# A transformer block on eight cores: eight row buffers, attention's sums one by one, last outputs block by block, rows turned in two steps

## What was changed

It has four parts. The first rows get eight buffers, all loads of x are issued at once ahead of the weights, ScalarE does most evictions of the turned rows, and VectorE's order is written out. Attention's sums are issued one at a time between other work. The last unit's outputs are turned, evicted and added in four blocks (TensorE's turning of two of them stands ahead of the last product), and the turning of any other last output goes into the unit behind it. The second chunk's rows are turned in two steps, the first one earlier, and their sums are spread over six units instead of four.

```diff
-    xbuf = [at("xbuf", [128, 2048], F32, R1 + 8 * KB * k) for k in range(4)]
+    YL = [at("yl", [128, 512], BF16, 152 * KB + 1024 * b) for b in range(4)]
+    xbuf = [at("xbuf", [128, 2048], F32, (R1 if k < 4 else R3) + 8 * KB * (k % 4)) for k in range(8)]
...
     def issue_x(e, k, half):
-        if k >= 4:
-            e.wait_ge(a_xn, 2 * (k - 3))
...
# SyncE
-                for k in range(4):
+                for k in range(8):
                     issue_x(e, k, 0)
                 load_raw(UNITS[0])
                 load_raw(UNITS[1])
-                for k in range(4, 8):
-                    issue_x(e, k, 0)
...
+            if c == 0:
+                e.wait_ge(p_prod, 7 * (FA0 + 8))      # FA0 + 8: first unit behind the first eight of down
+                e.wait_ge(s_xn[0], 16 * 4)
+                e.wait_ge(s_xn[1], 16 * 4)
+                turn_rows(TX[1], 0, 512, 0)
+                turn_rows(TX[1], 4096, 0, 1024)
             load_last(UNITS[base + FZ0])
             load_last(UNITS[base + FZ0 + 1])
             if c == 0:
-                turn_rows()                            # all four
+                e.wait_ge(p_prod, 7 * FZ0)
+                turn_rows(X7, X1A * 4096, 0, 0)
+                turn_rows(X7, X2B * 4096, 512, 1024)
...
# GpSimd, behind all units
+        for b, (o, h) in enumerate(((0, 1), (1, 0), (0, 0), (1, 1))):
+            e.wait_ge(a_yt, 2 * un.i + b + 1)
+            rows = dy[un.c * CH + h * 512:un.c * CH + (h + 1) * 512, :].rearrange("(j p) cc -> p j cc", p=128)
+            e.dma_start(rows[:, :, un.op * 256 + o * 128:un.op * 256 + (o + 1) * 128],
+                        YL[b][:].rearrange("p (j cc) -> p j cc", j=4), accum_op=ALU.add).then_inc(s_yl, 16)
...
# TensorE, in a unit
-            if un.kind == "fz" and un.op > 0:
-                transposes(UNITS[u - 1])
+            if w is not None and w.kind == "fz":
+                transposes(w)
...
+            if un is UNITS[-1]:
+                last_tiles(un, 0)
+                last_tiles(un, 1)
             product(un, BF, diff, D6, S1, False)
...
# VectorE, in a unit (attn_sums was five operations at the end of units EF0 + 5 and EF0 + 8)
+            if k == EF0 + 6:
+                attn_sum(un.c, 0, SB)
+            if k == EF0 + 8:
+                attn_sum(un.c, 0, DAB)
+            if k == EF0 + 9:
+                attn_sum(un.c, 1, SB)
+                attn_sum(un.c, 1, SA)
+                attn_sum(un.c, 1, DAB)
+            if k == WO0:
+                attn_in_place(un.c)
             beside(un, 1)
...
+            if k == EF0 + 6:
+                attn_sum(un.c, 0, SA)
             beside(un, 4)
...
-            if un.kind == "fz" and un.c == 0 and 3 <= un.op <= 6:
-                if un.op == 3:
+            if un.kind == "fz" and un.c == 0 and 1 <= un.op <= 6:
+                if un.op == 1:
                     e.wait_ge(s_xt, 16 * 4)
-                sums(1, un.op - 3)
+                for n in (2 * un.op - 2, 2 * un.op - 1):
+                    sums(1, n // 3, n % 3)
...
# VectorE, ahead of the units
+        tile_stats(0)
...
+        tile_stats(5)
+        scale_of(4)
+        tile_sums(0)
+        tile_stats(6)
+        scale_of(5)
+        tile_stats(7)
+        scale_of(6)
+        tile_sums(1)
+        scale_of(7)
+        diffs(UNITS[0])
+        tile_sums(2)
+        evict_xnt(6)
         evict_xnt(7)
+        tile_sums(3)
```

More of the change, by code:

```diff
@@ L194, in build_program @@
     s_msk = sem("s_msk")
-    s_x = [sem(f"s_x{k}") for k in range(4)]
+    s_x = [sem(f"s_x{k}") for k in range(8)]
     s_x1 = [sem(f"s_x1{k}") for k in range(2)]
@@ L206, in build_program @@
     s_yx = sem("s_yx")
+    s_yl = sem("s_yl")
     s_y = [sem(f"s_y{k}") for k in range(2)]
@@ L252, in build_program @@
     FZ0 = PER - 8
+    FA0 = QKV + 2 * GP[0] + 8
     TILES = (0, 4, 1, 5, 2, 6, 3, 7)
@@ L329, in by8, with act_tiles, dve_tiles, turned @@
         return ap.rearrange("p (g i) -> p g i", i=8)
+    def act_tiles(i):
+        return 2 * (i + 1) if i < 6 else 12 + i - 5
+    def dve_tiles(i):
+        return max(0, i - 5)
+    def turned(i, h):
+        col = TILES[i] % 4 * 128
+        if TILES[i] < 4:
+            return view(X7, X1A * 4096 + col, [[512, 8], [1, 128]]) if h == 0 else view(TX[0], 4096 + col, [[512, 8], [1, 128]])
+        return view(TX[0], col, [[512, 8], [1, 128]]) if h == 0 else view(X7, X2B * 4096 + col, [[512, 8], [1, 128]])
     def issue_x(e, k, half):
-        if k >= 4:
-            e.wait_ge(a_xn, 2 * (k - 3))
         rows = TILES[k] * 128 + 64 * half
-        e.dma_start(xbuf[k % 4][64 * half:64 * half + 64, :], dx[rows:rows + 64, :]).then_inc(s_x[k % 4], 16)
+        e.dma_start(xbuf[k][64 * half:64 * half + 64, :], dx[rows:rows + 64, :]).then_inc(s_x[k], 16)
     def sync_program(e):
@@ L376, in load_last, with turn_rows @@
             e.dma_start(ST[k][:], scr[un.c, un.op]).then_inc(s_scr[k], 16)
[L378 to L385, removed]
+        def turn_rows(t, o, r, q):
+            e.dma_start_transpose(view(t, o, [[512, 8], [1, 512]]), xnd[r:r + 512, q:q + 1024]).then_inc(s_xt, 16)
         for c in range(NCH):
@@ L420, in sync_program @@
         for k in range(2):
-            e.wait_ge(s_y[k], 16 * 8 * NCH)
+            e.wait_ge(s_y[k], 16 * (8 * NCH - 1))
+        e.wait_ge(s_yl, 16 * 4)
         e.wait_ge(s_yx, 16 * 16)
@@ L502, in gpsimd_program @@
                     add_out(UNITS[base + k - 1])
-            add_out(UNITS[base + PER - 1])
+            if c + 1 < NCH:
+                add_out(UNITS[base + PER - 1])
+        un = UNITS[-1]
+        for b, (o, h) in enumerate(((0, 1), (1, 0), (0, 0), (1, 1))):
[3 more added lines that the diff above has]
+                        YL[b][:].rearrange("p (j cc) -> p j cc", j=4), accum_op=ALU.add).then_inc(s_yl, 16)
     def tensor_program(e):
@@ L606, in unit @@
                 if un.c == 0:
-                    e.wait_ge(a_xnt, 8)
-                    e.wait_ge(v_xnt, 8)
+                    e.wait_ge(a_xnt, act_tiles(7))
+                    e.wait_ge(v_xnt, dve_tiles(7))
                 else:
                     e.wait_ge(s_xt, 16 * 4)
-                e.wait_ge(v_xs, 12 * (un.c + 1))
+                e.wait_ge(v_xs, 12 * un.c + 10)
             first = un.kind == "wo" and un.op == 0
             if first:
-                e.wait_ge(v_at, 10 * un.c + 6)
+                e.wait_ge(v_at, 10 * un.c + 4)
             if un.kind in ("fa", "fz") and un.op == 0:
@@ L626, in unit @@
                 beside(un, 1)
+                if k == 0:
+                    e.wait_ge(v_xs, 12 * un.c + 11)
                 if w is not None:
@@ L629, in unit @@
                 if first:
-                    e.wait_ge(v_at, 10 * un.c + 7)
+                    e.wait_ge(v_at, 10 * un.c + 5)
                 product(un, BC, block, 3, SA, True)
@@ L633, in unit @@
                 if first:
-                    e.wait_ge(v_at, 10 * un.c + 10)
+                    e.wait_ge(v_at, 10 * un.c + 6)
+                if k == 0:
+                    e.wait_ge(v_xs, 12 * un.c + 12)
                 if w is not None:
@@ L646, in unit @@
             beside(un, 5)
-            if un.kind == "fz" and un.op > 0:
-                transposes(UNITS[u - 1])
+            if w is not None and w.kind == "fz":
+                transposes(w)
+            if first:
+                e.wait_ge(v_at, 10 * un.c + 8)
             e.wait_ge(a_sn, 3 * u + 3)
@@ L651, in unit, with last_tiles @@
             beside(un, 6)
+            if first:
+                e.wait_ge(v_at, 10 * un.c + 10)
+            if un is UNITS[-1]:
+                last_tiles(un, 0)
+                last_tiles(un, 1)
             product(un, BF, diff, D6, S1, False)
             beside(un, 7)
+        def last_tiles(un, b):
+            e.wait_ge(v_f, 4 * un.i + b + 1)
+            e.wait_ge(a_yt, 2 * un.i)
+            for j in range(4):
+                ins = e.transpose(sideb(b)[:, j * 128:(j + 1) * 128],
+                                  OT[un.op % 2][:, b * 512 + j * 128:b * 512 + (j + 1) * 128], eye_b[:])
+            ins.then_inc(p_tp, 1)
         def transposes(un):
@@ L666, in transposes, with factors @@
                 ins.then_inc(p_tp, 1)
[L668 to L673, removed]
+        def factors():
+            e.wait_ge(s_eye, 16)
+            e.wait_ge(s_scl, 48)
+            e.transpose(BA[0:128, 0:44], scl_stage[0:44, 0:128], eye_f[0:44, 0:44]).then_inc(p_scl, 1)
+            e.transpose(BB[0:128, 0:44], scl_stage[0:44, 128:256], eye_f[0:44, 0:44]).then_inc(p_scl, 1)
+            e.transpose(BC[0:128, 0:16], scl_stage[0:16, 256:384], eye_f[0:16, 0:16]).then_inc(p_scl, 1)
+        e.wait_ge(v_const, 4)
         for i in range(8):
+            if i == 3:
+                factors()
             for h in range(2):
@@ L679, in tensor_program @@
                 if i >= 2:
[L680 to L683, removed]
+                    e.wait_ge(a_xnt, act_tiles(i - 2))
                 for j in range(8):
```

(115 more changed lines are left out.)

## The computation

```python
xn = _layernorm(x)                      # x: (2, 8192, 2048), float32
y = x + attn(xn) + ffn(xn)

# attn: q, k, v = xn @ Wq.T, xn @ Wk.T, xn @ Wv.T; 16 heads of 128; rotary embedding;
#       the scores are among the 16 heads of one row:
scores = einsum('bshd,bstd->bsht', q, k) / sqrt(128)
attn = einsum('bsht,bstd->bshd', softmax(scores), v) @ Wo.T
# ffn: weights are 8-bit integers, W = (wq - 128) * scale, hidden size 5632
ffn = qlinear(silu(qlinear(xn, wq_gate)) * qlinear(xn, wq_up), wq_down)
```

## Baseline

| | |
|---|---|
| timed runs | 2548.34, 2554.38, 2954.93 us; median 2554.38 us |
| profiled execution | 2543.76 us, span 2542.2 us |
| TensorE busy | 2440.4 us (96%) |
| VectorE busy | 1623.1 us (64%) |
| ScalarE busy | 1055.0 us (42%) |
| mean DMA rate | 138 GB/s |
| chain that ended last | TensorE 90%, VectorE 3%, DMA 2%, SyncE's queue 2% |

### One profiled run, no edit

One profiled execution on the slowest core, in us unless ns is written; L12 is line 12 of the kernel. 1 busy time (PEld: TensorE's weight loads), 2 busy tenths in 40 slices (PEclk: granted clock), 3 DMA queues, 4 the chain that ended last, 5 costly groups with the idle time before them and its releaser, 6 DMA issues.

```text
span 2542.2 us, 35776 instructions; the slowest of 8 cores (2534.0 to 2542.2 us)
## 1 busy us (share of the span) xinstructions
PE 2440.4 (96%) x11876; PEld 1131.7 (45%) x11876; DVE 1623.1 (64%) x2106; ACT 1055.0 (42%) x1456; POOL 161.5 (6%) x241
## 2 busy tenths in 40 slices
PE   2899999999999999999999999999999999999997
PEld 1344444444444444444444444444444444444443
DVE  5666657765656765677775556677565666566674
ACT  3333445513454445443332234543245444544433
POOL 0000000000010001000110000000001000100012
PEclk9999999999999999999999999999999999999998
DMA  6344226544585448323982222464428422852268
GB/s 169 112 170 141 92 84 150 133 145 170 158 192 197 166 125 191 133 83 98 257 193 83 88 95 73 125 156 137 174 81 191 127 83 81 190 160 83 85 175 172
DMA packets 152419, 350.71 MB, mean 138 GB/s; under 512 B 92498, under 2 KB 108928, under 8 KB 122288
## 3 DMA queue, kind: packets, MB, share of 16 engines
q0 software_dynamic: 44080, 218.37, 31.1%
q1 hardware_dynamic: 107520, 125.86, 17.0%
q10 hardware_dynamic: 640, 4.19, 0.7%
HBM read 186.90 MB, written 88.08 MB: 108 GB/s over the span
## 4 chain that ended last, share of the span: by engine, by line
PE 90%; DVE 3%; DMA 2%; SPq 2%; issue 1%; ACT 1%; DVEq 0%; ACTq 0%; POOL 0%; POOLq 0%
PE p L536 88%; SPq L385 1%; DMA raw<-wq 1%; DMA y<-yt 1%; PE ps L573 1%; DVE wdf L708 0%; PE ps L589 0%; DMA st<-scr 0%; ACT xn_b L1161 0%; PE ps L665 0%; DVE bn L763 0%; DMA vt<-Vb 0%; DMA Qb<-att 0%; DVE wdf L710 0%; DVE actp L902 0%
## 5 line engine op out<-in xcount | busy, mean ns | idle before, releaser
L536 PE MATMUL p<-X,wdf 128*128 128x512 bf16 x5440 | 1212.1, 380 | 0.6 <-ACT snap L1032 0.6
L536 PEld LDWEIGHTS p<-X,wdf 128*128 128x128 bf16 x5440 | 528.9, 98 | 622.0 <-issue 4.4
L536 PE MATMUL p<-X,raw 128*128 128x512 bf16 x2176 | 497.4, 381 | 2.8 <-DVE X L783 2.8
L708 DVE TENSOR_TENSOR wdf<-raw 128x3072 bf16<-128x3072 bf16 (+1 forms) x200 | 344.0, 1720 | 77.1 <-DMA raw<-wd 48.9
L536 PE MATMUL p<-actp,wdf 128*128 128x512 bf16 x1716 | 380.5, 379 | 3.4 <-DVE wdf L708 2.3
L1032 ACT ACTIVATE snap<-p 128x512 f32<-128x512 f32 x200 | 119.4, 597 | 501.9 <-PE p L536 432.0
L536 PEld LDWEIGHTS p<-X,raw 128*128 128x128 bf16 x2176 | 212.2, 98 | 254.3 <-issue 7.2
L839 DVE TENSOR_TENSOR snap<-snap,p 128x512 f32<-128x512 f32 x200 | 137.4, 687 | 242.8 <-PE p L536 230.5
L976 ACT ACTIVATE raw<-raw,zp_t 128x2048 bf16<-128x2048 bf16 (+1 forms) x136 | 265.2, 1950 | 37.6 <-DVE wdf L710 37.3
L536 PEld LDWEIGHTS p<-actp,wdf 128*128 128x128 bf16 x1716 | 167.0, 98 | 203.9 <-issue 6.2
L710 DVE TENSOR_TENSOR wdf<-raw 128x2048 bf16<-128x2048 bf16 (+1 forms) x200 | 239.2, 1196 | 0.0
(11 more groups left out here) (116 smaller groups left out, 1438.0 us busy)
## 6 DMA issues: line engine op xcount, KB each, us to landing
raw<-wg POOLq DMA_DIRECT2D x44, 1024.0 KB, 5.1
raw<-wu POOLq DMA_DIRECT2D x44, 1024.0 KB, 5.0
scr<-st POOLq DMA_DIRECT2D x32, 1024.0 KB, 8.8
raw<-wd POOLq DMA_DIRECT2D x32, 896.0 KB, 9.6
raw<-wq SPq DMA_DIRECT2D x16, 1024.0 KB, 6.0
raw<-wk SPq DMA_DIRECT2D x16, 1024.0 KB, 5.4
raw<-wv SPq DMA_DIRECT2D x16, 1024.0 KB, 5.7
raw<-wo SPq DMA_DIRECT2D x16, 1024.0 KB, 5.6
```

The lines of the kernel that those rows point to most:

```text
L536: ins = e.matmul(bank, weights(un, k, j), operand(un, name, j), start=(first and j == 0), stop=(j == un.nj - 1), skip_group_check=True)
L708: e.tensor_tensor(view(df, 0, [[n, 3], [1, n]]), view(raw, 0, [[n, 3], [1, n]]), view(raw, 3 * n, [[0, 3], [1, n]]), ALU.subtract).then_in ...
```

## Expected

TensorE was taken to bound the kernel nearly everywhere, leaving roughly 100 us of idle time to win back. Gains of 27 + 12 + 5 + 5 = 49 us from near 2551 us gave 2502 us, range 2489 to 2518 us.

## Measured

The edit hardly moved the run time (-0.27%).

Over 20 runs of each kernel, the changed kernel takes 2542.6 us (median) and the kernel before 2549.96 us; the ratio is 0.9973, with a 95% interval of 0.9960 to 0.9985. It is 0.27% faster, where about 2% was forecast. (Some runs were disturbed: medians here are over all runs of a kernel, ratios compare the undisturbed ones, and single times are those of undisturbed ones.)

The account below looks back on a forecast made before the run.

Parts of the forecast that it names:

- the start: Up to the first product: eight buffers stop holding loads back, so it begins near 54 us, 27 us saved.
- attention's sums: TensorE's waits of 7.8 and 5.3 us in the two chunks: sums done one by one return about 12 us.
- the chunk boundary: Earlier turning of half the rows removes the 3.0 us `outT` wait; with moved transposes, about 5 us saved.
- the end: After the last product: block by block, the last add is issued 4 to 5 us earlier; 5 us saved.
- The slower outcome: Sums ahead of VectorE's PSUM reads delay products in more units, weights land too late: about 2560 us, chance 0.02.

## Looking back

### Why the prediction was wrong

The prediction summed four gains, 27 us at the start, 12 at attention's sums, 5 at the chunk boundary and 5 at the end, to 2502 us. The measured time is 2542.6 us, 0.27% below the kernel before.

**The main cause of the outcome**: the two turns (DMA transposes) of the second chunk's rows that were moved forward were put among copies of x to y, and together they delayed a 1 MB weight load to 52.7 us on the slowest core, so that TensorE stood still for 38.5 us. That ate nearly the whole gain of the other parts. With only this part undone the kernel took 2503.43 us (ratio 0.9818, 0.9779 to 0.9856); with this part alone in the kernel before, it took 2587.02 us (1.0147 times before). Copies alone beside the loads do no harm (medians: copies 7.7 us, loads 4.9 and 6.1 us), turns alone beside the loads do little (turns 11.1 and 17.1 us, loads 13.0 and 6.8 us, no wait). Both together give 65.9 us for the second turn and 35.0 and 47.2 us for the second and third copy. With the copies moved behind, everything else unchanged, the kernel took 2502.14 us; with the turns moved behind the copies instead, 2501.84 us.

**The step that failed** is the sentence that turning half of the rows earlier frees the queue for the last partial sums and, with the moved transposes of the chunk's last output, brings about 5 us. The gain at the place that was left is real: the 3.0 us wait for `outT` (last outputs, formed with partial sums that are loaded again) and a 2.0 us wait at the chunk boundary are gone. But the prediction priced only the place left, and not the place of arrival: what the early turns do there was put at nothing, without a look at what runs beside them. There they cost 38.5 us of waiting on the slowest core. The diff kept the copies where they were, and the trace of before would have shown them, behind the first group's down units, one per unit, from

```profile
756.92 0.51 POOL L444 DMA_DIRECT2D y<-x  x1
```

Nothing in it showed what the three kinds of transfer do to each other, for before the change they never met; but that a moved transfer meets new company could have been read, and deserved a wider range. Even without the collision this part is worth little: 2502.14 us with it and the copies moved, 2503.43 us without it, a difference no larger than that between runs. The prediction gave a chance of 0.53 to a time within 2% of before, and that came, but by a mechanism that it did not name.

**The start** was right: 27 us forecast, 27.2 us measured on the profiled core (first product at 53.68 instead of 80.84 us). Eight buffers let all loads run through, and from the last tile's statistics to the first product it took 14.9 us, for which 15 us had been taken. One step of the working came out better than it stood: five loads in 25.4 us make 40.6 us for eight and 45.7 us for nine, not 38 and 43 us, yet the last tile of x did land at 37.9 us.

**Attention's sums** were right in kind and somewhat too large: 12 us forecast. The 7.8 and 5.3 us of waits are gone, and about 3.9 us of new waits have come, 3.6 us of them for the in-place sums, which now stand together at the head of the first `wo` unit; so 9.2 us.

**The end** was mis-sized: 5 us forecast, 16.9 - 13.3 = 3.6 us measured. The issue went as forecast: the last add starts 3.6 us behind the last product instead of 8.7 us, 5.1 us earlier. No price was put on the landing, though twice as many descriptors were named, and it is longer: from the last add's start to the end of the span it takes 9.7 us instead of 8.2 us. Without the collision it is longer still on the slowest core, 12.2 us with the early turns undone and 13.6 us with the copies moved, so that the whole end takes 15.8 and 17.2 us there and little or nothing of this gain is left. Why the adds land later was not tried.

Together these parts give 27.2 + 9.2 + 5 + 3.6 = 45 us. In the profiled executions 2542.2 - 45 + 38.5 = 2535.7 us, and the span is 2534.2 us, so the sum closes to 1.5 us. Without the collision the forecast of 2502 us was met as a total, 2502.14 us with the copies moved. That it was met so closely is in part luck: in that run's profile the gain is 2542.2 - 2500.0 = 42.2 us and not 49 us, with nothing left of it at the end, and the forecast counted from 2551 us where the profiled execution of before took 2543.76 us.

**The slower outcome** that the prediction named, sums on VectorE holding up products in more units, did not come: those new waits are the 3.9 us above. The one that did come was not named.

How the collision comes about stays open. Standing in the shared queue explains little of it: the copy ahead of the late load in its queue landed about 4 us after that load was issued, and the load took 52.7 us. With the copies sent through ScalarE's queue instead of the weights' own, TensorE's waits there were 4.9 to 17.2 us per core, instead of 13.3 to 38.5 us, and the kernel took 2517.32 and 2526.72 us. But there the copies also went out later, so the queue is not shown to be what helped. The turns' packets are recorded as slower beside copies (35.8 instead of 10.4 us in sum for the same 8256 packets). With the copies in ScalarE's queue these sums are 10.9 and 10.8 us on two cores, and TensorE still waits 5.4 and 4.9 us on them. Where in the path to memory the time goes was not tried.

The Trainium skill, "DMA: Bandwidth & Descriptors", section "Queues, rings and completion order", says that each DMA engine takes turns between the queues that have work for it, a packet at a time. The run with the copies in a queue of their own agrees in one point: its first load beside them took 22.1 us on the slowest core, where it took 11.7 us with the copy behind it in its own queue. The slow packets, at 66 GB/s from 740 to 750 us, are not explained by it.

### What to carry to other kernels

When a change moves a transfer, read two stretches of the trace before: the one that it leaves and the one that it enters, with every DMA queue in both. DMA transposes beside plain loads, or memory-to-memory copies beside loads, can each be harmless while all three together hold up the engine that feeds TensorE. And where an engine's fixed order handles the next unit's load ahead of the present unit's results, one late load stops two units. A median over two or three transfers can hide the one that is late: look at the longest.

### What the runs showed of the hardware that was not expected

- Two DMA transposes of 1 MB each landed in 11.1 and 17.1 us beside weight loads and a store, and in 10.9 and 65.9 us beside weight loads, a store and memory-to-memory copies. From 740 to 770 us the recorded packet times add up to more than the time of all 16 engines, while the rate fell to 66 to 153 GB/s. With the early turns alone put into the kernel before, the slowest core waited 52.5 us.
- The collision varies by core at the same place of the program: TensorE's waits in it were 13.3 to 38.5 us over the eight cores of the changed kernel, and with the early turns alone seven cores waited 22 to 52.5 us while one waited 5.3 us. The slowest core sets the time, so the mean would have understated it.
- Moving the copies to another queue, where they also went out later, shortened the delay without ending it: TensorE still waited 4.9 to 17.2 us per core.
